# Broadcast loads from eight copies in DRAM, and three of ten layer 1 steps computed in split halves

**Profiler page.** The page is one execution under the profiler, slowest core; times in us unless marked ns, Lnnn a source line. Parts: engine busy times, 40 slices in busy tenths (PEclk is TensorE's granted clock), DMA queues, the critical chain, the costliest instruction groups (busy, mean ns, idle before and its releaser), DMA issues.

```text
span 852.6 us, 8821 instructions
## 1 busy us (share of the span) xinstructions
PE 789.4 (93%) x2546; PEld 443.2 (52%) x2546; DVE 627.0 (74%) x512; ACT 356.5 (42%) x539; POOL 512.4 (60%) x400
## 2 busy tenths in 40 slices
PE   1038999999999999999999999999999999999997
PEld 1025555555555555555555555555655556555554
DVE  3026788877587788887887787877887878876674
ACT  0025444444544434444544444554544445444421
POOL 6767705776677756877567767777567773333210
PEclk9999999999999999999999999999999999999999
DMA  6009999999899998999999999999989988999992
GB/s 195 7 10 225 231 241 244 246 232 216 203 224 233 225 216 200 228 228 226 219 215 228 228 223 208 230 231 218 241 201 230 242 202 208 235 229 209 228 217 49
DMA packets 65805, 177.38 MB, mean 208 GB/s; under 512 B 17422, under 2 KB 22798, under 8 KB 65655
## 3 DMA queue, kind: packets, MB, share of 16 engines
q1 hardware_dynamic: 55799, 174.55, 89.1%
q0 software_dynamic: 9984, 2.58, 2.9%
HBM read 174.43 MB, written 2.63 MB: 208 GB/s over the span
## 4 chain that ended last, share of the span: by engine, by line
PE 82%; POOL 10%; issue 5%; DMA 1%; ACT 1%; DVE 1%; POOLq 0%; DVEq 0%; ACTq 0%
PE psum L756 55%; PE psum L766 9%; POOL rows L424 7%; PE psum L738 6%; PE psum L773 5%; POOL zl L429 2%; PE psum L713 2%; PE psum L731 2%; PE psum L789 2%; PE psum L721 1%; DMA rows<-tbl_dram,ids_now 1%; PE psum L781 1%; PE psum L685 0%; ACT zh L611 0%; ACT squares L610 0%
## 5 line engine op out<-in xcount | busy, mean ns | idle before, releaser
L756 PE MATMUL psum<-products,w 128*128 128x512 f32 x1216 | 552.6, 593 | 2.1 <-DVE products L496 2.1
L496 DVE TENSOR_TENSOR products<-products,psum 128x1024 f32<-128x1024 f32 x320 | 379.6, 1218 | 62.9 <-DMA products<-x_dram 56.9
L424 POOL DMA_INDIRECT rows<-tbl_dram,ids_now x312 | 311.2, 997 | 121.1 <-issue 93.6
L756 PEld LDWEIGHTS psum<-products,w 128*128 128x128 f32 x1216 | 230.6, 190 | 229.5 <-issue 201.2
L429 POOL TENSOR_TENSOR zl<-squares,zh 128x1024 fp32r<-128x1024 f32 x84 | 201.0, 2394 | 178.6 <-ACT zh L611 173.8
L610 ACT ACTIVATE squares<-psum 128x1024 f32<-128x1024 f32 (+1 forms) x128 | 117.3, 917 | 86.9 <-PE psum L738 86.5
L611 ACT ACTIVATE zh<-psum 128x1024 fp32r<-128x1024 f32 (+1 forms) x128 | 117.1, 915 | 0.0
L738 PE MATMUL psum<-xsel,sel 104*128 104x512 f32 (+1 forms) x224 | 111.5, 568 | 1.9 <-DVE xsel L486 1.9
L513 DVE TENSOR_TENSOR zh<-products,zh 64x512 fp32r<-64x512 f32 x32 | 67.2, 2098 | 60.3 <-ACT zh L617 60.0
L635 ACT ACTIVATE maps<-psum 128x512 f32<-128x512 f32 x32 | 19.1, 597 | 179.7 <-PE psum L756 169.4
L766 PE MATMUL psum<-zh,w0h 128*128 128x512 f32 x192 | 81.8, 426 | 0.2 <-ACT zh L611 0.2
(11 more groups left out here) (48 smaller groups left out, 338.0 us busy)
## 6 DMA issues: line engine op xcount, KB each, us to landing
products<-x_dram SPq DMA_DIRECT2D x640, 256.0 KB, 7.4
rows<-tbl_dram,ids_now POOLq DMA_INDIRECT x312
x_dram<-xrows SPq DMA_DIRECT2D x32, 80.0 KB
w<-w_dram SPq DMA_DIRECT2D x1, 1280.0 KB, 9.3
top<-top_dram SPq DMA_DIRECT2D x2, 512.0 KB, 10.5
squares<-w0a_dram SPq DMA_DIRECT2D x1, 448.0 KB, 3.2
products<-w0b_dram SPq DMA_DIRECT2D x1, 448.0 KB, 4.1
maps<-sel_dram SPq DMA_DIRECT2D x1, 364.0 KB
```

The costliest lines, as they stand in the source:

```text
L424: pool.indirect_dma_start(rows[:, f * DIM:(f + 1) * DIM], None, tables[f], bass.IndirectOffsetOnAxis(ap=ids_now[:, f:f + 1], axis=0)).then ...
L496: dve.tensor_tensor(to, to, hid[:, tile % 2:tile % 2 + 1, :].to_broadcast([P, PAIR, COLS]), ALU.mult).then_inc(multiplied, 1)
L756: ins = pe.matmul(acc[tile % 2], w1[:, c + n, :], products[:, prod(e), n * COLS:(n + 1) * COLS], start=(opens(e) and n == 0), stop=(closes ...
```

**Old kernel.**

| what | value |
|---|---|
| time, median of 3 runs | 854.89 us (854.66 to 855.26) |
| profiled execution: its time, its span | 854.4 us, 852.6 us |
| PE busy | 789.4 us (93%) |
| DVE busy | 627.0 us (74%) |
| POOL busy | 512.4 us (60%) |
| ACT busy | 356.5 us (42%) |
| DMA, mean over the span | 208 GB/s |
| granted PE clock | 0.998 |

**Task.**

```python
e = jnp.stack([tbl_0[ids[:, 0]], ..., tbl_38[ids[:, 38]]], axis=1)      # 1024 x 39 x 16
z0 = jnp.einsum('bid,bjd->bdij', x0, x0).reshape(B, D, F0 * F0)
cur0 = jax.nn.relu(jnp.einsum('bdk,kl->bld', z0, W0))                   # 128 maps
next_h, direct0 = jnp.split(cur0, 2, axis=1)
z1 = jnp.einsum('bid,bjd->bdij', x0, next_h).reshape(B, D, F0 * Fk)     # 39 * 64 = 2496 terms
cur1 = jax.nn.relu(jnp.einsum('bdk,kl->bld', z1, W1))
result = jnp.sum(jnp.concatenate([direct0, cur1], axis=1), axis=-1)
h = jnp.concatenate([result, dense_ctx], axis=1)
h = jnp.maximum(h @ W_top1 + b_top1, 0.0)
h = jnp.maximum(h @ W_top2 + b_top2, 0.0)
y = h @ W_top3
```

**Change tried.** Each tile's rows of x are stored in DRAM eight times instead of once, by two transfers, and a layer 1 step is spread by one transfer over 128 partitions, in which each of 16 stored rows serves 8 partitions. Three of ten layer 1 steps a tile (`V`) are split: ACT rounds the product tile to `zh`, DVE subtracts to `zl`, and PE takes three fp32r matmuls a chunk with halves of the weights that are made once at the start. In DVE's slots the low parts now come before the multiply; on PE the low matmuls come first in a slot. The events are reordered (`R` opens layer 0), and `products` has ten buffers. The weights of layer 1 are laid out in the order of the new rows.

```diff
+STEPS1 = CH1 // PAIR
+LAST = FPAD - 3
+ENGINES = 16
+COPIES = ENGINES // 2
...
-TILE_EVENTS = "FF0F0H0RFFTFFFF"
-FIRST_EVENTS = "FFZFZHZRFFTFFFF"
+TILE_EVENTS = "FFR0F0F0FVTVHVF"
+FIRST_EVENTS = "FFRZFZFZFVTVHVF"
 FIRST_TILES = 3
 TOWER_AT = {1: (12, "M"), 2: (8, "N")}
-AHEAD = {"F": 0, "H": 0, "0": 1, "Z": 1, "R": 1, "T": 2}
-LAYER0, LAYER1, SPLITS, TOWER = "0ZR", "FH", "0ZRH", "MNY"
-HEAD_EVENTS = [("T", 0)] + [("Z", 0)] * 2 + [("T", 1), ("Z", 0), ("R", 0)] + [("-", None)] * 3
+AHEAD = {"F": 0, "H": 0, "V": 0, "0": 1, "Z": 1, "R": 1, "T": 2}
+LAYER0, LAYER1, WHOLE, TOWER = "0ZR", "FHV", "0ZV", "MNY"
+HEAD_EVENTS = [("T", 0), ("R", 0), ("Z", 0), ("Z", 0), ("T", 1), ("Z", 0)] + [("-", None)] * 3
...
-NSPLIT = 5
+NSPLIT = 8
+NLOW = 4
 NSQ = 4
-NPROD = 8
+NPROD = 10
 FILL_LEAD = 3
 MULT_LEAD = 4
 ACT_LEAD = 2
+ROUND_LEAD = 3
 LOW_LEAD = 1
-LOW_LAG = 2
+LAG0 = 3
+LAG1 = 1
 SPREAD_LEAD = 6
-STORE_LAG = 0
+STORE_LAG = -1
 RELU_LAG = 3
 SUM_LAG = RELU_LAG + 3
 
...
-        x_dram = nc.dram_tensor("x_dram", (RING, 2, CH1, COLS), F32, kind="Internal").ap()
+        x_dram = nc.dram_tensor("x_dram", (RING, 2 * STEPS1, COPIES, PAIR, COLS), F32, kind="Internal").ap()
...
-                if opens(e) and tile == 0:
-                    sp.wait_ge(x_stored[0], 16)
-                for h in range(2):
-                    if h and closes(e) and tile + 1 < TILES:
-
-                        sp.wait_ge(x_stored[(tile + 1) % RING], 16 * ((tile + 1) // RING + 1) + i * 16)
-                    src = x_dram[tile % RING, h, c:c + PAIR, :]
-                    sp.dma_start(products[h * NEXT:h * NEXT + NEXT, prod(e), :].rearrange("p (n c) -> p n c", n=PAIR),
-                                 src.partition_broadcast(NEXT)).then_inc(spread[prod(e)], 16)
+                if opens(e) and tile in (0, TILES - 1):
+                    sp.wait_ge(x_stored[tile % RING], 32 * (tile // RING + 1))
+                src = x_dram[tile % RING, c:c + 2].rearrange("h r n c -> (h r) (n c)")
+                src = bass.AP(src.tensor, src.offset, [src.ap[0], (0, P // ENGINES), src.ap[1]])
+                sp.dma_start(products[:, prod(e), :], src).then_inc(spread[prod(e)], 16)
...
-                sp.dma_start(x_dram[tile % RING].rearrange("h n c -> (h n) c"),
-                             xrows[:, tile % XRING, :]).then_inc(x_stored[tile % RING], 16)
+                for n in range(PAIR):
+                    if n and tile >= 2:
+
+                        sp.wait_ge(x_stored[(tile - 1) % RING], 32 * ((tile - 1) // RING + 1) + i * 32)
+                    src = xrows[n:FPAD:PAIR, tile % XRING, :]
+                    src = bass.AP(src.tensor, src.offset, [src.ap[0], (0, COPIES), src.ap[1]])
+                    sp.dma_start(x_dram[tile % RING, :, :, n, :], src).then_inc(x_stored[tile % RING], 16)
...
             def low1(e, i):
+                was = user_before(e, "whole", NLOW)
+                if was is not None:
+                    wait_split(dve, was, i)
+                dve.wait_ge(rounded, through("rounds", e, i))
+                dve.tensor_tensor(zl[:, lo(e), :], products[:, prod(e), :], zh[:, half(e), :].bitcast(F32),
+                                  ALU.subtract).then_inc(low_v, 1)
+
...
-                if kind_of(e + MULT_LEAD) in tuple(LAYER1):
-                    multiply(e + MULT_LEAD, i)
                 if kind_of(e + LOW_LEAD) == "Z":
                     low0(e + LOW_LEAD, i)
                 if kind_of(e + LOW_LEAD) == "R":
                     low_rest(e + LOW_LEAD, i)
                 if kind_of(e + LOW_LEAD) == "H":
+                    low_last(e + LOW_LEAD, i)
+                if kind_of(e + LOW_LEAD) == "V":
                     low1(e + LOW_LEAD, i)
+                if kind_of(e + MULT_LEAD) in tuple(LAYER1):
+                    multiply(e + MULT_LEAD, i)
                 if kind_of(e + LOW_LEAD) == "T":
                     split_x(e + LOW_LEAD, i)
...
+            def round_high(e, i):
+                act.wait_ge(multiplied, through("steps1", e, i))
+                wait_halves(act, e, i)
+                act.copy(zh[:, half(e), :], products[:, prod(e), :]).then_inc(rounded, 1)
...
             def high0(e, i):
                 _, tile, c = events[e]
-                wait_acc(e, i)
                 pe.wait_ge(squared, through("steps0", e, i))
                 for n in range(PAIR):
                     for w in (w0h, w0l):
                         pe.matmul(acc[tile % 2], w[:, c + n, :], zh[:, half(e), n * COLS:(n + 1) * COLS],
-                                  start=(opens(e) and n == 0 and w is w0h), stop=False)
+                                  start=False, stop=False)
...
+            def high1(e, i):
+                _, tile, c = events[e]
+                pe.wait_ge(rounded, through("rounds", e, i))
+                for n in range(PAIR):
+                    for w in (w1h, w1l):
+                        pe.matmul(acc[tile % 2], w[:, split_chunks.index(c), n, :],
+                                  zh[:, half(e), n * COLS:(n + 1) * COLS], start=False, stop=False)
+
+            def low1(e, i):
+                _, tile, c = events[e]
+                wait_low(pe, e, i)
+                for n in range(PAIR):
+                    ins = pe.matmul(acc[tile % 2], w1h[:, split_chunks.index(c), n, :],
+                                    zl[:, lo(e), n * COLS:(n + 1) * COLS], start=False, stop=False)
+                ins.then_inc(split1_done, 1)
 
             def slots_of(e, i):
-                if kind_of(e) in tuple(LAYER1):
+                if kind_of(e - LAG0) in ("0", "Z"):
+                    low0(e - LAG0, i)
+                if kind_of(e) == "R":
+                    rest0(e, i)
+                if kind_of(e - LAG1) == "H":
+                    last1(e - LAG1, i)
+                if kind_of(e - LAG1) == "V":
+                    low1(e - LAG1, i)
+                if kind_of(e) in ("F", "H"):
                     native(e, i)
                 if kind_of(e) in ("0", "Z"):
                     high0(e, i)
+                if kind_of(e) == "V":
+                    high1(e, i)
                 if kind_of(e + FILL_LEAD) in tuple("T" + LAYER0 + TOWER):
                     fill(e + FILL_LEAD, i)
-                if kind_of(e - LOW_LAG) in ("0", "Z"):
-                    low0(e - LOW_LAG, i)
-                if kind_of(e - LOW_LAG) == "R":
-                    rest0(e - LOW_LAG, i)
-                if kind_of(e - LOW_LAG) == "H":
-                    last1(e - LOW_LAG, i)
 
```

More of the change, by code:

```diff
@@ L83 @@
 LAY_OUT_AT = 33
-GATHER_AT = 36
+GATHER_AT = 37
 GATHER_END = 30
@@ L195, in build @@
     counted = {"fills": "T" + LAYER0 + TOWER, "slots": "T" + LAYER0 + TOWER, "copies": "T", "steps0": LAYER0,
-               "splits": SPLITS, "steps1": LAYER1, "native": "FH", "rounds": "H", "low_v": "ZRH", "low_p": "0"}
+               "splits": LAYER0 + "HV", "whole": WHOLE, "splits0": LAYER0, "splits1": "HV", "steps1": LAYER1,
+               "native": "FH", "rounds": "HV", "low_v": "ZRHV", "low_p": "0"}
     upto = {}
@@ L204, in build @@
     assert not (a_block["slots"] % SLOTS or a_block["splits"] % NSPLIT or a_block["steps0"] % NSQ
-                or a_block["steps1"] % NPROD)
+                or a_block["steps1"] % NPROD or a_block["whole"] % NLOW)
+    split_chunks = sorted({c for kind, _, c in events if kind == "V"})
     def through(name, e, i):
@@ L214, in build @@
         last[layer, tile] = e
-        if kind == "H":
+        if kind in "HV":
             split_of[tile] = e
@@ L228, in half, with lo @@
         return (upto["splits"][e] - 1) % NSPLIT
+    def lo(e):
+        return (upto["whole"][e] - 1) % NLOW
     def sq(e):
@@ L257, in build @@
         zh = sb("zh", [P, NSPLIT, WIDE], F32R)
-        zl = sb("zl", [P, NSPLIT, WIDE], F32R)
+        zl = sb("zl", [P, NLOW, WIDE], F32R)
         w0h = sb("w0h", [P, CH0, MAPS], F32R)
@@ L262, in build @@
         w1x = sb("w1x", [P, 2, MAPS], F32R)
+        w1h = sb("w1h", [P, len(split_chunks), PAIR, MAPS], F32R)
+        w1l = sb("w1l", [P, len(split_chunks), PAIR, MAPS], F32R)
         sel = sb("sel", [KR, CH0, P], F32R)
@@ L311, in build @@
         low_p = sem("low_p")
-        split_done = sem("split_done")
+        split0_done = sem("split0_done")
+        split1_done = sem("split1_done")
         native_done = sem("native_done")
@@ L344, in wait_low, with wait_split @@
                 engine.wait_ge(low_v, through("low_v", e, i))
+        def wait_split(engine, e, i):
+            if events[e][0] in LAYER0:
+                engine.wait_ge(split0_done, through("splits0", e, i))
+            else:
+                engine.wait_ge(split1_done, through("splits1", e, i))
         def wait_read(engine, e, i):
@@ L349, in wait_read, with wait_halves @@
                 engine.wait_ge(native_done, through("native", e, i))
-            else:
-                engine.wait_ge(split_done, through("splits", e, i))
+            elif events[e][0] == "V":
+                wait_low(engine, e, i)
```

(74 more changed lines are left out.)

**Predicted.** The prediction took PE to bound the kernel: 29 to 34 us saved there gave about 824 us, and DVE eating a third of the gain, with DMA following, made it 833 us, between 818 and 866.

**Outcome.** New time over old: 1.2546, so slower.

The change made the kernel slower: 1072.41 us (1069.25 to 1075.85, 4 runs) against 854.78 us before, a ratio of 1.2546 with a 95% interval of 1.2506 to 1.2585. The profiled execution of the new kernel took 1072.81 us, its span is 1071.0 us, and its granted PE clock is 0.914 instead of 0.998.

The account below looks back on a forecast made before the run.

Parts of the forecast that it names:

- the path: Tile time set by the engines' work: PE 24.1 us, DVE 24.2 us, DMA 22 us, against 25 us before.
- PE gets 29 to 34 us back by three split steps a tile: PE, layer 1: each of 96 split steps saves 0.30 to 0.35 us, giving about 824 us.
- its unit: PE matmul spacing: fp32r matmuls start 0.23 us apart, against 0.44 us for each fp32 one.
- DVE eats a third of that gain: DVE: three low parts of 1.22 us add 3.7 us to 20.5 us a tile, a tight fit costing a third.
- the wait for ScalarE's rounding: DVE: the new order takes away its waits for the rounding, 60.0 us idle over 32 tiles.
- DMA carries 11% more bytes, at some 280 GB/s: DMA: eight copies raise 5.2 MB a tile to about 5.8 MB; at an estimated 280 GB/s a tile needs 22 us.
- the 321 GB/s of the first loads: DMA: rate of loads with a source row for each partition, the upper value for the 280 GB/s estimate.
- The way to the other side: DMA: copies do not raise the rate, 26 us a tile at some 235 GB/s, about 887 us; slower had chance 0.21.

**Why the prediction was wrong.**

The prediction was 833 us, between 818 and 866, and faster with a chance of 0.75. The kernel took 1072.41 us instead of 854.78.

**The main cause is the place of the stores in SyncE's list, which the prediction did not look at.** SyncE issues the stores of a tile's eight copies and the spreads (the loads that lay stored rows of x over the partitions) in one order. The change puts the stores one slot earlier than before, and SyncE stands 15.5 us a tile (496.5 us in all) until ScalarE has copied the tile, with the next spreads behind it. DMA runs dry, the two stores then take 1.6 us to issue, the next spread lands 7.7 us later, and DVE, PE and the next tile's transposes follow in turn: a loop of 30.6 us a tile in the stretch read instead of about 25. With the stores four slots later, two waits of SyncE moved with them and the same work, the kernel took 939.41 us, 133 us less; with native steps in place of the split ones the same move took it from 1009.28 to 872.77 us, 137 us less.

The step that failed is therefore the path: the prediction added up what each engine has to do in a tile (24.1 us on PE, 24.2 on DVE, 22 on DMA), took the time from the fullest with a third of the gain off, and put the wait of the spreads behind a store at nothing. No engine was overloaded (PE was busy for 79% of the span and DVE for 65%, less than before); the new order closed a ring of waits through SyncE, DMA, DVE, PE and ScalarE. Standing at the store does not cost by itself: SyncE stood there 232.1 us in the kernel before and 332.9 us with the later stores. It costs where too few spreads have been issued ahead of it: DVE waited 149.6 us for spreads with the early stores and 16.0 with the late ones.

PE's busy time is 51 us longer with the early stores than with the late ones (843.6 against 792.8 us for the same matmuls), at a granted clock of 0.914 against 0.956; in the stretch read, PE was granted 0.50 for some 6 us after it had stood for 4.91. How much of the 133 us goes through the clock, how much is SyncE's standing, and how much the 640 KB of stores that go ahead of the next spread, was not separated: a run that stored each row once instead of eight times was meant for that, and took 3336.76 us because its spreads were left to about two DMA engines. No run put the stores back by just the one slot that the change had moved them.

**PE gets 29 to 34 us back by three split steps a tile.** The gain did not come, though its unit was right: the fp32r matmuls of the split steps start 0.23 us apart at the full clock in the new trace, as read before. The split steps cost 63 us with the store where the change has it (1072.41 against 1009.28) and 67 us with it later (939.41 against 872.77). They are the second cause, and with the stores they make up 200 of the 218 us lost. With the later stores and most of each low part left out, so that little of the price was left, PE was busy for 776.6 us against 792.9 with native steps, 16 us less, and the time did not follow (874.76 against 872.77).

**DVE eats a third of that gain.** This is the term that was mis-sized, and not in the sum of DVE's work. The prediction took 1.22 us for a low part, 3.7 us a tile, and 24.2 us a tile for DVE in all. In the new kernel a low part took 1.78 us in the mean, 170.7 us in all, 5.3 us a tile; yet DVE was busy for 701.2 us, 21.9 us a tile, less than forecast, as two older subtracts became shorter (67.2 to 22.0 us and 58.2 to 21.8). Their groups in the kernel after:

```profile
L561 DVE TENSOR_TENSOR zh<-products,zh 64x512 fp32r<-64x512 f32 x32 | 22.0, 689 | 0.5
...
L547 DVE TENSOR_TENSOR zh<-squares,zh 12x512 fp32r<-12x512 f32 x32 | 21.8, 683 | 71.1 <-ACT zh L664 71.1
```

The price was paid in waits. The prediction expected the new order to take away the wait for ScalarE's rounding (60.0 us before the first of these groups). There it went (0.5 us idle), but it came up in two other places, 71.1 us before the second group and 73.2 us before the low parts, and PE waited 108.7 us for low parts. With the low parts cut to 64 of 1024 columns, the later stores kept, the time fell from 939.41 to 874.76 us; moving ScalarE's rounding ahead instead, so that DVE's wait for it before the low parts fell from 78.2 to 16.9 us, brought only 15 us (924.32). So the length of DVE's own subtracts, not the wait for their input, is most of the second cause. Whether that length costs as load on DVE (busy for 74% of the span with the later stores) or because PE waits for its end, no run separates.

Part of the length is waiting inside the operation, while GpSimd subtracts, as the timeline of the kernel after shows (start, length, engine, what):

```profile
589.38 4.07 DVE L555 TENSOR_TENSOR zl<-products,zh 128x1024 fp32r<-128x1024 f32 x1 [1.57 <-ACT zh L669]
...
589.99 2.38 POOL L466 TENSOR_TENSOR zl<-squares,zh 128x1024 fp32r<-128x1024 f32 x1
```

DVE's 4.07 us end 1.08 us after GpSimd's subtract does (593.45 and 592.37 us), which is nearly the 1.22 us of an undisturbed one. In this trace 21 of the 96 low parts lasted over 1.3 us, 3.76 us in the mean, and each of them overlaps a subtract of GpSimd; the other 75 took about 1.22 us. In the kernel with one stored copy, where no low part met a subtract of GpSimd, all 96 did:

```profile
L555 DVE TENSOR_TENSOR zl<-products,zh 128x1024 fp32r<-128x1024 f32 x96 | 117.2, 1221 | 1.2
```

The Trainium skill, on the page SBUF — State Buffer, section "SBUF: two separate sides", calls the port pair that DVE and GpSimd share an exclusive lock, held for a whole instruction, which a DVE operation with two SBUF inputs takes too when GpSimd's reads SBUF. The end of DVE's record agrees with that; who came first the records do not settle, as DVE's starts 0.61 us before GpSimd's. So 1.22 us was right for most low parts, and waits beside GpSimd make up the difference to 1.78.

**DMA carries 11% more bytes, at some 280 GB/s.** The bytes were right, the rate was not. With the stores later and native steps, DMA moved 241 GB/s from 300 to 700 us, against 222 before: 9% more rate for 11% more bytes. At a share of 0.97 it moved 244, so 280 was out of its reach, and the 321 GB/s of the first loads was no measure for spreads. The sums were also loose: 5.8 MB a tile take 20.7 us at 280 GB/s and 24.7 us at 235, not the 22 and 26 us of the prediction. This still is not what made the kernel slow: with later stores and native steps the same bytes went through in 872.77 us. The 18 us by which that is above the kernel before were not taken apart. They hold the bytes, the ten buffers and the new order of events; DVE waits 153.6 us for spreads there, against 56.9 before.

**The way to the other side** was named as copies that do not raise the rate, at 887 us. The bytes of the copies did outgrow the rate (11% against 9%), but the way that was taken, the order in one issuing queue, was not among those named.

**What to carry to other kernels.**

When a transfer that waits for a computed result is moved in a queue, count what stands behind it: from the moment its input is ready, add the issue time and the landing time of the next transfer, and compare this with the work that is still ahead of the engine that needs it. Sums of work for each engine do not see such a ring. Before work is moved from PE to DVE to save PE time, take its price in the company of GpSimd, not alone, and ask who waits for its end and whether another limit (here, as it seems, DMA at a share of 0.97) lets the gain through at all.

**What the runs showed of the hardware that was not expected.**

With each row stored once, a transfer over 128 partitions whose source has two rows ran as if on two of sixteen DMA engines: 53 GB/s and 13.0% of the engines' time, and 3336.76 us for the kernel. With sixteen source rows (eight copies of each) the same spreads ran at 241 GB/s. So the two engines moved some 26 GB/s each (53/2), while sixteen together moved 15 each (241/16): an engine moved less when all worked than when two did, and what sets the rate of all, no run isolates. Giving each source row to 8 partitions instead of 64, in one transfer instead of two, changed it by 9% only (222 to 241 GB/s).
